# A quadratic form for key norms, spread heads, late scaling and moved row sums in a twelve-layer kernel

### What does this kernel compute?

```python
# layer 1, cross attention: root-mean-square norms of context, queries and keys
features_n = rmsnorm(features, fn_w)
Q = rmsnorm(text @ Wq_w.T + Wq_b, qn_w)
K = rmsnorm(features_n @ Wk_w.T + Wk_b, kn_w)
attended = softmax(Q @ K.T / sqrt(512)) @ features_n

# layer 2, self attention: 32 query heads of 16 features, 8 key/value heads, rotary, causal
q, k, v = heads(x @ wq.T, 32), heads(x @ wk.T, 8), heads(x @ wv.T, 8)
q, k = rope(q), rope(k)
out = softmax(causal(q @ repeat(k, 4).T / 4)) @ repeat(v, 4)
return out @ wo.T

# layer 3, self attention: here each token is a sequence of length 1, so softmax is 1
# and the output is v of each of 8 groups times its 4 heads' summed output weights
# layer 0 and layer 3 feed-forwards: x @ W.T + bias + a low-rank term
x = x + layer(layernorm(x))
```

### What was edited?

- Layer 1: TensorE multiplies the turned key weights by themselves to a 512 by 512 form, of which only the upper block triangle is built, with the off-diagonal blocks doubled. Each context tile goes through this triangle; VectorE adds a line made from the bias and takes the product with the context rows, summed by row, which is the squared norm. ScalarE's squares go. Layer norm and query projection move ahead of the tiles.
- Layer 2 self attention: turned keys and values of all eight heads are spread into block-diagonal tiles, so that four heads share one 128-deep score product. Probabilities are normalised in each step, on VectorE, and the output comes out turned. An ahead unit moves into the part before the steps.
- Layer 3: the output weights of one group are loaded and summed in each iteration of the cross attention's loop; the values' weights are loaded there too.
- Late scaling in layer 0's cross attention and feed-forward and in layer 3's self attention and feed-forward: the layer norm only subtracts the mean, and the scale is applied at the query projection or the residual. Products with zeros are placed ahead of three of these layers' transposes, and TensorE no longer waits for the constants before its first ones.

```diff
+    def ln_dve_late(self, v, ph):
+        k.link(v.bn_stats(k.stats, k.x))
+        k.link(v.bn_aggr(k.mv, k.stats))
+        v.tensor_scalar(k.xn, k.x, k.mv[:, 0:1], None, ALU.subtract).then_inc(ph.mark("ln_xn"), 1)
+        v.tensor_scalar(k.var, k.mv[:, 1:2], 1e-5, None, ALU.add).then_inc(ph.mark("ln_var"), 1)
+        v.wait_ge(*ph.done("ln_rstd"))
+    def add_scaled_output(self, v, ph):
+        v.scalar_tensor_tensor(out=k.x, in0=k.ps(7), scalar=k.rstd, in1=k.x, op0=ALU.mult, op1=ALU.add).then_inc(ph.drain("y"), 1)
+    def warm(self, pe, bank, n):
+        for _ in range(n):
+            pe.matmul(self.k.ps(bank)[:, 0:P], self.k.zeros, self.k.zeros, start=True, stop=True)
...
 class L0Xattn, pe:
+        pe.wait_ge(*p.room("s"))
+        self.warm(pe, 0, 10)
+        pe.wait_ge(k.sem("load_const"), 16)
+        self.ln_pe(pe, p)
+        self.warm(pe, 0, 4)
...
 class L1Xattn, pe:
+        for i in range(DC):
+            pe.wait_ge(*p.room(f"form{i}"))
+            for c in range(DC):
+                last = pe.matmul(k.ps(i)[:, i * P:D], self.wkn[:, c, i * P:(i + 1) * P], self.wkn[:, c, i * P:D], start=c == 0, stop=c == DC - 1)
+            last.then_inc(p.fill(f"form{i}"), 1)
+        self.ln_pe(pe, p)
...
+        for c in range(DC):
+            last = pe.matmul(k.ps(5), self.bkc[:, c:c + 1].broadcast_to([P, P]), self.wkn[:, c, :], start=c == 0, stop=c == DC - 1)
+        last.then_inc(p.fill("line"), 1)
...
         for t in range(KT):
             pe.wait_ge(*p.room(f"k{t}"))
-            self.project(pe, k.ps(4 + t % 2), self.wk, D, src=k.ctxT[:, :, t * P:(t + 1) * P]).then_inc(p.fill(f"k{t}"), 1)
+            for i in range(DC):
+                last = pe.matmul(k.ps(4 + t % 2)[:, i * P:D], k.ctxT[:, i, t * P:(t + 1) * P], self.form[:, i, i * P:D], start=i == 0, stop=i == DC - 1)
+            last.then_inc(p.fill(f"k{t}"), 1)
...
 class L1Xattn, act:
-            act.activation(self.rows[t % 4], self.rows[t % 4], ACT.Square, accum_out=self.k_ssq[:, t:t + 1]).then_inc(p.mark(f"ksq{t}"), 1)
 class L1Xattn, dve:
+            v.tensor_tensor_reduce(out=self.waste, in0=self.rows[t % 2], in1=k.ctxN[:, t, :], scale=1.0, scalar=0.0,
+                                   op0=ALU.mult, op1=ALU.add, accum_out=self.k_ssq[:, t:t + 1]).then_inc(p.mark(f"ksq{t}"), 1)
...
 class CrossAhead (layer 3's loop), dve:
             self.dve_queries(v, b, g)
+            if not self.rope:
+                k.layers["L3a"].dve_rows(v, b, g, g)
             self.dve_attend(v, b, g)
...
 class L2Attn, pe:
+        def scores(i):
+            pe.matmul(k.ps(i % 2), self.qT[:, (i // 2) * P:(i // 2 + 1) * P], self.spread_keys[:, (i % 2) * 512:(i % 2 + 1) * 512],
+                      start=True, stop=True).then_inc(p.fill(f"s{i}"), 1)
+        def attend(i):
+            pe.wait_ge(*p.drained(f"pT{i}"))
+            out = k.ps(6)[:, (i // 2) * P:(i // 2 + 1) * P]
+            for j in range(4):
+                g = 4 * (i % 2) + j
+                last = pe.matmul(out, self.spread_values[:, g * P:(g + 1) * P], self.pT[i % 2][:, j * P:(j + 1) * P], start=i == 0 and j == 0,
+                                 stop=i == self.STEPS - 1 and j == 3, skip_group_check=True)
...
+        for i in range(self.STEPS):
+            if i + 1 < self.STEPS:
+                scores(i + 1)
+                k.ahead3.pe(pe, 21 + i)
+            pe.wait_ge(*p.done(f"norm{i}"))
+            pe.wait_ge(*p.room(f"pT{i}"))
+            self.turn(pe, k.ps(2 + i % 2), self.probs[i % 2], 4).then_inc(p.fill(f"pT{i}"), 1)
+            if i >= 1:
+                attend(i - 1)
 class L2Attn, dve:
+        def norm(i):
+            pr = heads(self.probs[i % 2], 4)
+            v.wait_ge(*p.done(f"exp{i}"))
+            k.link(v.reduce_sum(self.sum, pr, AX_X))
+            k.link(v.reciprocal(self.inv, self.sum))
+            v.tensor_tensor(pr, pr, per_head(self.inv, P), ALU.mult).then_inc(p.mark(f"norm{i}"), 1)
+        for i in range(self.STEPS + 1):
+            if i >= 1:
+                norm(i - 1)
+            if i < self.STEPS:
+                shift(i)
...
 class L3Attn:
+    def dve_rows(self, v, ph, g, group):
+        v.wait_ge(*ph.loaded("load_rows", g))
+        v.tensor_tensor(self.pair, self.rows[:, 0:1024], self.rows[:, 1024:2048], ALU.add).then_inc(ph.mark("pair"), 1)
+        v.wait_ge(*ph.done("pair", g))
+        out = self.sums[:, bass.ds(group * 512, 512)] if not isinstance(group, int) else self.sums[:, group * 512:(group + 1) * 512]
+        v.tensor_tensor(out, self.pair[:, 0:512], self.pair[:, 512:1024], ALU.add).then_inc(ph.mark("row_sum"), 1)
...
 class L3Attn, pe (the same in L3Ffn, with room("e")):
+        pe.wait_ge(*p.room("v0"))
+        self.warm(pe, 5, 9)
         self.ln_pe(pe, p)
+        self.warm(pe, 5, 2)
```

More of the change, by code:

```diff
@@ L474, in dve @@
         k, p = self.k, self.p
-        self.ln_dve(v, p)
+        self.ln_dve_late(v, p)
         v.wait_ge(*p.loaded("load_pack"))
@@ L482, in dve @@
         v.wait_ge(*p.filled("y"))
-        self.add_output(v, p)
+        self.add_scaled_output(v, p)
 class SelfAttention(Layer):
@@ L762, in __init__ @@
                                     ("bkT", "6"), ("q", "6"), ("q_var", "k_var"), ("q_rs", "k_rstd"), ("qT", "6"), ("q2T", "6"), ("c", "6")]
-                                + [(f"wkn{c}", str(c)) for c in range(DC)] + keys + rows_
+                                + [(f"wkn{c}", str(c)) for c in range(DC)] + [(f"form{c}", str(c)) for c in range(DC)] + LN_EVENTS + [("line", "5")] + keys + rows_
                                 + [(f"s{c}", str(c)) for c in range(DC)] + [("a0", "6"), ("a1", "7"), ("shift", "shift"), ("exp", "l1x_exp"),
@@ L777, in __init__ @@
         self.probsT = heads(stage[:, 0:2048], KT)
-        self.rows = [stage[:, 2048 + 512 * j:2560 + 512 * j] for j in range(4)]
+        self.rows = [stage[:, 2048 + 512 * j:2560 + 512 * j] for j in range(2)]
+        self.line, self.waste = stage[:, 3072:3584], stage[:, 3584:4096]
+        self.form = self.wk
         s = k.small
@@ L783, in __init__ @@
         self.f_ssq = s[:, 80:96]
-        self.bkc = s[:, 96:100]
+        self.bkc, self.bk_ssq = s[:, 96:100], s[:, 100:101]
         self.scale = float(D) ** -0.5
@@ L817, in pe @@
             last.then_inc(p.fill(f"wkn{c}"), 1)
+        for c in range(DC):
+            pe.wait_ge(*p.drained(f"wkn{c}"))
+        for i in range(DC):
[4 more added lines that the diff above has]
+        self.ln_pe(pe, p)
+        pe.wait_ge(*p.drained("bkT"))
+        pe.wait_ge(*p.room("line"))
+        for c in range(DC):
+            last = pe.matmul(k.ps(5), self.bkc[:, c:c + 1].broadcast_to([P, P]), self.wkn[:, c, :], start=c == 0, stop=c == DC - 1)
+        last.then_inc(p.fill("line"), 1)
+        pe.wait_ge(*p.drained("ln"))
+        pe.wait_ge(*p.room("q"))
+        self.project(pe, k.ps(6), self.wq, D).then_inc(p.fill("q"), 1)
         pe.wait_ge(*context_loaded(k))
+        for i in range(DC):
+            pe.wait_ge(*p.drained(f"form{i}"))
         for t in range(KT):
             pe.wait_ge(*p.room(f"k{t}"))
-            self.project(pe, k.ps(4 + t % 2), self.wk, D, src=k.ctxT[:, :, t * P:(t + 1) * P]).then_inc(p.fill(f"k{t}"), 1)
[L822 to L828, removed]
+            for i in range(DC):
+                last = pe.matmul(k.ps(4 + t % 2)[:, i * P:D], k.ctxT[:, i, t * P:(t + 1) * P], self.form[:, i, i * P:D], start=i == 0, stop=i == DC - 1)
+            last.then_inc(p.fill(f"k{t}"), 1)
+            if t == 2:
                 pe.wait_ge(*p.drained("q"))
                 self.turn(pe, k.ps(6), self.q, DC).then_inc(p.fill("qT"), 1)
-            if t == 7:
+            if t == 5:
                 self.pe_second(pe)
@@ L893, in act @@
             act.activation(self.wkn[:, c, :], k.ps(c), ACT.Copy).then_inc(p.drain(f"wkn{c}"), 1)
[L894 to L897, removed]
-            act.activation(self.rows[t % 4], self.rows[t % 4], ACT.Square, accum_out=self.k_ssq[:, t:t + 1]).then_inc(p.mark(f"ksq{t}"), 1)
+        for i in range(DC):
+            act.wait_ge(*p.filled(f"form{i}"))
+            own, rest = slice(i * P, (i + 1) * P), slice((i + 1) * P, D)
+            if i < DC - 1:
+                act.activation(self.form[:, i, rest], k.ps(i)[:, rest], ACT.Copy, scale=2.0)
+            act.activation(self.form[:, i, own], k.ps(i)[:, own], ACT.Copy).then_inc(p.drain(f"form{i}"), 1)
+        self.ln_act(act, p)
+        act.wait_ge(*p.filled("line"))
+        act.activation(self.line, k.ps(5), ACT.Copy, scale=2.0).then_inc(p.drain("line"), 1)
         for c in range(DC):
@@ L2098, in sp @@
         self.load(sp, "v", 0).then_inc(b.mark("load_v"), 16)
+        if not self.rope:
+            k.layers["L3a"].load_rows(sp, 0).then_inc(b.mark("load_rows"), 16)
         sp.wait_ge(*f.filled("k3"))
@@ L2118, in iteration @@
                 self.load(sp, "v", g + 1).then_inc(b.mark("load_v"), 16)
+            if not self.rope:
+                sp.wait_ge(*b.done("pair", g))
```

(113 more changed lines are left out.)

126 lines of the change are left out of this document (47 added, 79 removed).

### What does the profiler show before the change?

The page is one execution under the profiler, slowest core; times in us unless marked ns, Lnnn a source line. Parts: engine busy times, 40 slices in busy tenths (PEclk is TensorE's granted clock), DMA queues, the critical chain, the costliest instruction groups (busy, mean ns, idle before and its releaser), DMA issues.

```text
span 1746.2 us, 20740 instructions
## 1 busy us (share of the span) xinstructions
PE 1664.3 (95%) x7744; PEld 1059.8 (61%) x7744; DVE 1017.8 (58%) x1661; ACT 435.4 (25%) x876; POOL 60.1 (3%) x75
## 2 busy tenths in 40 slices
PE   8999889999999999999999999899999999999996
PEld 4455444457676643665566556565667778677774
DVE  2234322258888637778777877443276666766654
ACT  1311111134343320222022202231122333223320
POOL 0000000000000000000000000000101011000100
PEclk9999999999999999999999999999999999999998
DMA  9155540056676461221122213160311221212033
GB/s 352 62 182 174 192 188 1 12 206 244 249 298 248 174 196 43 79 69 64 59 80 67 66 54 121 46 247 21 95 52 48 78 67 41 78 48 91 29 165 140
DMA packets 69491, 206.34 MB, mean 118 GB/s; under 512 B 4408, under 2 KB 52536, under 8 KB 53568
## 3 DMA queue, kind: packets, MB, share of 16 engines
q1 hardware_dynamic: 33472, 187.78, 29.9%
q10 hardware_dynamic: 35968, 17.83, 3.5%
HBM read 189.54 MB, written 16.06 MB: 118 GB/s over the span
## 4 chain that ended last, share of the span: by engine, by line
PE 81%; DVE 10%; ACT 4%; issue 4%; ACTq 1%; POOL 0%; DMA 0%; DVEq 0%; POOLq 0%; SPq 0%
PE bank L246 12%; PE wide L2138 12%; PE wide L246 10%; PE wide L2251 10%; PE bank L297 7%; PE wide L297 4%; PE wide L1138 4%; PE bank L1190 3%; PE bank L1751 3%; DVE mem L2442 3%; PE wide L2145 3%; PE bank L239 3%; ACT mem L2363 2%; PE bank L598 2%; PE bank L1170 1%
## 5 line engine op out<-in xcount | busy, mean ns | idle before, releaser
L246 PE MATMUL bank<-mem 128*128 128x128 f32 (+3 forms) x1192 | 311.8, 415 | 7.2 <-ACT mem L234 5.6
L246 PEld LDWEIGHTS bank<-mem 128*128 128x128 f32 x1192 | 175.6, 194 | 122.5 <-issue 112.5
L2251 PE MATMUL wide<-mem 128*128 128x129 f32 x2048 | 242.9, 276 | 6.9 <-ACT mem L2363 6.9
L2138 PE MATMUL wide<-mem 128*128 128x512 f32 x512 | 243.3, 600 | 4.3 <-issue 2.4
L2251 PEld LDWEIGHTS wide<-mem 128*128 128x128 f32 x2048 | 235.0, 192 | 19.4 <-ACT mem L2363 9.7
L2416 DVE TENSOR_TENSOR mem<-wide,mem 128x512 f32<-128x512 f32 x256 | 176.4, 692 | 113.1 <-PE wide L2138 110.4
L246 PE MATMUL wide<-mem 128*128 128x128 f32 (+2 forms) x864 | 205.3, 389 | 1.8 <-ACT mem L234 1.1
L246 PEld LDWEIGHTS wide<-mem 128*128 128x128 f32 x864 | 127.6, 192 | 78.8 <-issue 74.0
L2442 DVE TENSOR_TENSOR mem<-mem 128x2048 f32<-128x2048 f32 (+1 forms) x80 | 144.0, 1861 | 41.2 <-ACT mem L2357 41.2
L2138 PEld LDWEIGHTS wide<-mem 128*128 128x128 f32 x512 | 89.0, 190 | 108.7 <-issue 70.8
L297 PE MATMUL bank<-mem 128*128 128x512 f32 (+1 forms) x344 | 148.6, 578 | 4.0 <-issue 4.0
(11 more groups left out here) (300 smaller groups left out, 1557.1 us busy)
## 6 DMA issues: line engine op xcount, KB each, us to landing
mem<-in_l1a SPq DMA_DIRECT2D x16, 2048.0 KB, 7.3
mem<-in_l1a SPq DMA_DIRECT2D x8, 2560.0 KB, 8.5
mem<-in_l2x SPq DMA_DIRECT2D x16, 1024.0 KB, 5.1
mem<-in_l3x SPq DMA_DIRECT2D x16, 1024.0 KB, 5.0
mem<-in_l0a SPq DMA_DIRECT2D x8, 1536.0 KB, 6.4
mem<-in_l0a SPq DMA_DIRECT2D x8, 1024.0 KB, 4.9
l2x_values<-mem ACTq DMA_DIRECT2D x32, 256.0 KB, 2.3
mem<-scan_cs SPq DMA_DIRECT2D x8, 1024.0 KB, 6.8
```

Of the source, the lines that this page charges most:

```text
L246: last = pe.matmul(out[:, 0:n], src[:, o, :], w[:, o, :], start=start and o == 0, stop=stop and o == DC - 1)
L2138: pe.matmul(self.k.ps(t % 2), self.keysT[:, t * P:(t + 1) * P], self.qT, start=True, stop=True).then_inc(ph.fill(f"s{t}"), 1)
L2251: last = pe.matmul(k.ps(2 + h // 2)[:, h % 2 * (P + 1):(h % 2 + 1) * (P + 1)], self.probsT[:, c:c + P], self.values[:, t, :], start=t == 0 ...
```

### What were the times without the change?

| engine, stretch (us from the start) | busy us | granted clock |
|---|---|---|
| TensorE, whole span | 1664.3 (95%) | 0.986 |
| VectorE, whole span | 1017.8 (58%) | |
| ScalarE, whole span | 435.4 (25%) | |
| TensorE, layer 1 norms and keys, 236 to 308 | 68.69 of 72 | 0.98 |
| TensorE, layer 2 self attention's steps, 1150 to 1192 | 42.00 of 42 | 0.93 |
| TensorE, one iteration of layer 3's loop, 1316.65 to 1371.3 | 53.62 of 54.65 | 1.00 |
| TensorE, layer 3 self attention, 1708.4 to 1729 | 16.41 of 20.6 | 0.92 |
| VectorE, the same stretch | 16.28 of 20.6 | |
| TensorE, layer 3 feed-forward, 1729 to 1746.2 | 9.77 of 17.2 | 0.80 |

### What was expected?

TensorE was taken to bound the changed stages, except layer 3's self attention, where VectorE's row sums end last. Savings of 9 + 9 + 4 + 3.5 + 2.5 = 28 us off 1746.7 gave 1719 us, between 1710 and 1732.

### Faster or slower?

The edit saved 1.4% of the run time.

The changed kernel takes 1723.38 us (median of four runs, 1720.75 to 1726.21) against 1748.33 us before; the ratio is 0.9857 with a 95% interval of 0.9830 to 0.9884. It is 25 us, or 1.4%, faster. Its profiled execution took 1721.3 us with a span of 1719.5 us.

What follows compares the result with a forecast made beforehand.

Steps and rivals of the forecast that it cites:

- five terms: Whole kernel: savings of 9 (layer 1), 9 (layer 2), 4 and 3.5 (layer 3) and 2.5 us (layer 0).
- the fifth, 2.5 us for layer 0: Layer 0: late scaling and the earlier start were to save another 2.5 us.
- the triangle makes a key tile 2.16 us instead of 3.45: Layer 1: 1,280 of 2,048 columns streamed, sixteen tiles 34.5 instead of 55.2 us, about 12 us of building; 9 us saved.
- VectorE's pair of operations per tile: Layer 1: VectorE's pair, 0.75 us, then an estimated 0.85, was to stay under TensorE's 2.16 us a tile.
- a step shrinks from 5.44 to 4.74 us: Layer 2 self attention: scores one 0.86 us product, query turn gone; with ahead unit moved and output's scaling and turn gone, 9 us.
- its chain on VectorE: Layer 2 self attention: shift 2.1, exponential 0.7 and normalising 1.6, together 4.4 us, were to just hide in the 4.74 us step.
- All of 4 us were forecast from VectorE's row sums: Layer 3 self attention: with the row sums moved out, it follows TensorE and ends 4 us sooner.
- VectorE's idle gap of 2.16 us in the loop: Layer 3 loop: row sums of 1.22 + 0.69 us per group fall in this idle gap and cost nothing.
- 3.5 us were forecast from the clock and late scaling together: Last feed-forward: projection from 6.90 to some 3.9 us at full clock; warming products and late scaling save about 3.5 us.

### Why was the prediction right, and where it was not?

The forecast was 1719 us (1710 to 1732), a gain of 28 us; measured were 1723.4 us and 25 us. The gain was added up from five terms. Four came out near their size, one of them partly by luck, and the fifth, 2.5 us for layer 0, came to nothing.

**The main cause: TensorE streams fewer columns, above all in layer 1.** It was said that the triangle makes a key tile 2.16 us instead of 3.45, less some 12 us for the form and the bias line, 9 us saved. The trace shows 2.17 us a tile and 8.87 + 3.44 us for form and line, which saves 8.2 us over sixteen tiles; the layer went from 115.01 to 104.70 us, 10.3 us, the largest part of the 25. The other 2 us were not in the forecast: TensorE's wait of 1.65 us for the layer norm, which the form now covers, and 0.4 us of clock in the first tiles before the change. With the whole 512 by 512 form instead of its triangle, all else kept, the tiles were 3.45 us again, the layer took 132.90 us and the kernel 1749.1 us, so the gain hangs on the columns that the triangle leaves out. VectorE's pair of operations per tile, a possible new limit, stayed behind TensorE.

**Layer 2's self attention: near in sum, partly by luck.** It was said that a step shrinks from 5.44 to 4.74 us and that a turn and a scaling go, 9 us in all. A step is 4.77 us and the layer went from 69.07 to 60.46 us. But the old layer's length held lost clock: its first 8.55 us of steps had a granted clock of 0.60, and its output projection took 5.41 us where 3.71 suffice, together 5.0 us by the lengths of the same products at full clock. With the old layer put back alone it took 66.98 us, lost 2.9 us to the clock at another place, and comes to 64.05 us without that, as the kernel before does. The changed layer lost 1.5 us. So about 5.1 of the 8.6 us are the new order, against 9 forecast, and about 3.5 are clock, an estimate from these rows. Products with zeros in the old layer's waits brought it to 65.76 us, but gave back less than they were put there for, since they took time themselves.

The new order saves less than was said because its chain on VectorE does not hide at both ends. VectorE takes 4.37 us a step with the new normalising; TensorE stood 1.11 and 0.27 us ahead of the first two turns of the probabilities and 1.98 us ahead of the last. The unit of a later layer's value projection that moved ahead of the steps sends a store that lands after 12.1 us beside the 8 MB of weights for the next feed-forward, but this cost TensorE only 0.7 to 0.8 us. Holding these loads back made that store quick and two later ones late, and the layer 64.76 us.

The Trainium skill, "DMA: Bandwidth & Descriptors", section "Issuing engines are not separate DMA queues", says that transfers started by different engines run on the same 16 DMA engines and interleave. The trace agrees: the store comes from ScalarE's queue, the loads from SyncE's, and the store lands after 12.1 us while the DMA engines run at 413 GB/s, against a median of 2.8 us for the ten such stores in and around this layer.

**Layer 3's self attention and row sums: right in size, with two causes.** All of 4 us were forecast from VectorE's row sums; 3.77 were measured (21.77 to 18.00). With the sums put back into the layer it took 20.76 us, 2.8 more, and an iteration of the loop stayed at 54.7 us, so VectorE's idle gap of 2.16 us in the loop did hide them. Without the products with zeros the layer took 19.65 us, 1.65 more. The two effects overlap: before the change VectorE itself stood 2.65 us in the middle of its sums for TensorE, whose value products took 8.87 us there and 7.41 after.

**The last feed-forward: right.** 3.5 us were forecast from the clock and late scaling together and 3.61 measured. The projection was expected to need 3.9 us at full clock and took 4.59 at a granted clock of 1.00, so full clock gave 2.3 us, not 3. Without the products with zeros its projection went from 4.59 to 6.29 us and the layer from 12.31 to 14.08, so they are worth about half; the other 1.84 us against the 15.92 before hold the shorter layer norm, some 0.75 us, and clock that differs between runs.

**The step that failed: "late scaling and the earlier start save another 2.5 us in layer 0".** Neither arrived. In the cross attention the queries are ready 2 us earlier (20.45 instead of 22.49 us), but TensorE then stands. Its timeline in the changed kernel (start, length, instruction, in brackets the idle time before it):

```profile
22.37 4.08 PE L266 MATMUL wide<-mem 128*128 128x512 f32 x5 [2.56 <-issue]
```

The products with the context start at 22.37 us, 22.63 before. What TensorE waits for is the load of the context. The trace of the kernel before shows its issue (start, length) and the time to its landing:

```profile
3.08 0.62 SPq L344 DMA_DIRECT2D mem<-in_ctxT  x1
DMA to landing us min/median/max: 19.5/19.5/19.5
```

It landed at 22.58 us there, just ahead of its products, so an earlier start had nothing to win; in the changed kernel it landed at 22.28 us (19.2 after the same issue). In each of the three traces in which TensorE stood here, its products start about 0.1 us after the landing. After the wait the clock falls, as the windows of the changed kernel show (stretch, length, busy time by engine, then granted clock, share of the DMA engines, GB/s):

```profile
22.00:38.00 16.00, 15.63 (x33) 6.90 (x34) 0.00 (x0) 0.00 (x0) 0.00 (x0) 0.89 1.03 406
```

The same stretch had 1.00 before, and its products took 13.97 us instead of 15.67. Over the seven traces of the changed layer (one without the products with zeros) it is the same: where TensorE stood 2.3 to 2.6 us for the context, the products took 15.67 to 16.72 us and the layer 56.88 to 57.65; where the queries came later, they took 13.97 to 14.00 and the layer 55.06 to 56.39. In these traces the faster start cost more than it gave. In layer 0's feed-forward the late scaling lies behind ScalarE, which first copies and sends a unit of a later layer's values. The chain (start, length, what):

```profile
224.47 0.61 ACT mem L327
...
225.10 0.37 ACTq L330
...
225.51 0.61 ACT mem L254
```

The last line copies the turned layer norm; it waited for ScalarE, not for the scaling, and the layer took 13.58 us (13.50 before). The kernel before had the same two pieces of ScalarE ahead of this copy. With this term at zero the forecast would have been 25.5 us of gain; that this is so close to the 25 measured is partly luck, since some 3.5 us of the measured gain are clock in layer 2 and 1.9 us net lie in layers to which the forecast gave nothing.

**What is left** lies in layers whose code did not change: layer 0's self attention took 159.55 to 162.71 us over the traces of the eight kernels and layer 1's feed-forward 16.67 to 18.38, at a granted clock of 1.00 where it took 16.69 and of 0.91 where it took 18.36. Layer 1's changed cross attention took 104.69 to 104.70 us in four traces and 107.78 and 108.91 us in two, at a granted clock of 0.97 and 0.95, so its gain is 6 to 10 us by the trace that is taken. The 3.15 us gained in layer 0's self attention and the 1.69 lost in layer 3's cross attention, where the iterations kept their 54.7 us and the first twelve score products took 7.26 instead of 5.80 us, are of this size and say nothing of the change.

### What carries over to other kernels?

Where an engine is busy 95% of the time, count the columns that it streams in each changed stage: in layer 1 that sum, 9 us, came out at 8.2. Before a stage's length is priced as work, subtract what it lost to the clock, and ask of every saving whether the next thing that the engine waits for (a load, another engine's queue) would have let it go on earlier. Work moved into a gap on another engine costs nothing only if its loads and stores find a gap too.

### What did the runs show of the hardware?

After several waits of 0.4 to 0.9 us in a row TensorE's granted clock sometimes fell, and not at the same place in every run. With the same code of layer 2's self attention the loss was in one trace in the first steps (an ahead unit of 4.88 instead of 2.58 us) and in the output projection (5.41 instead of 3.71), and in another in the output projection alone (6.64 us). The changed layer took 60.41 to 60.95 us in four traces, the old one 69.07 and 66.98 us.

The Trainium skill, "TensorE: Matmul & The Clock Gate", section "What's actually happening", says that the throttled state is the default and activity releases it. The trace agrees in kind: products with zeros in the waits kept the last projection at 4.59 us and a granted clock of 1.00, and without them it took 6.29 us at 0.73.

A store of 192 KB took about 2.1 us with little else under way and up to 15.2 us beside loads that moved more than 400 GB/s.
